# One-core attention and FFN block: GpSimd's eight bias additions go behind its last tile, a seventh tile goes to VectorE, and the head of the projection loads its biases later and warms TensorE

### What is the reference?

```python
x = x + tanh(g_xattn) * cross_attention(layernorm(x), ctx)      # 16 heads of 32, mask over keys
h = gelu(qlinear(layernorm(x), W1, b1))                         # 4096 tokens, 512 -> 2048
x = x + tanh(g_ffn) * qlinear(h, W2, b2)                        # 2048 -> 512

def qlinear(x, W, b):
    xq, sx, zx = affine_quantize(x)      # scale and zero point from the min and max of ALL of x
    wq, sw = sym_quantize(W)
    return einsum(xq - zx, wq) * (sx * sw) + b
```

### Which lines change?

GpSimd's eight additions of b2 all go behind its last tile. `EARLY` becomes 7, so that tile 6 is scaled by ScalarE and finished by VectorE, and GpSimd starts with tile 7. In the projection GpSimd issues its seven loads behind its constants and behind the first low part of the context (`cl_ready` 3), and waits for them at its end. ScalarE issues the load of bq behind the high part of Wv, with a semaphore of its own. TensorE runs 24 matmuls on the high part of Wk as soon as that is there; nothing reads their result.

```diff
@@ stage_project, GpSimd
-            for dst, src in rows:
-                pool.dma_start(dst[:], src, allow_slow_non_contiguous=True).then_inc(rows_in, 16)
             chain(nc.gpsimd.memset(k.q_rows[:], 0.0))
...
             pool.sem_inc(fill_done, 1)
-            pool.wait_ge(rows_in, 16 * len(rows))
             pool.wait_ge(cl_ready, 3)
+            for dst, src in rows:
+                pool.dma_start(dst[:], src, allow_slow_non_contiguous=True).then_inc(rows_in, 16)
...
             with pool.Fori(0, B - 1) as b:
                 for s in range(2):
                     parts(b + 1, s)
+            pool.wait_ge(rows_in, 16 * len(rows))
@@ TensorE
             pe.wait_ge(consts_done, 1)
+            pe.wait_ge(hi_done, 1)
+            keep_warm(nc, tp[0][:], k.wh[:, 0, 0, 0:P], k.wh[:, 0, 0], 24)
             pe.wait_ge(lo_done, 1)
@@ ScalarE
+                if head:
+                    act.wait_ge(q_cols_in, 16)
                 for e in range(4):
                     act.wait_ge(projected, OUT * (n + 2) + 9 + e)
...
-            for dst, src in ((k.bk, d["bk"]), (k.bq, d["bq"])):
-                act.dma_start(dst[:], src.rearrange("(c p) -> p c", p=P), allow_slow_non_contiguous=True).then_inc(cols_in, 16)
+            def column(dst, src, landed):
+                act.dma_start(dst[:], src.rearrange("(c p) -> p c", p=P), allow_slow_non_contiguous=True).then_inc(landed, 16)
+
+            column(k.bk, d["bk"], cols_in)
...
             high_weight(1)
-            act.wait_ge(cols_in, 32)
+            column(k.bq, d["bq"], q_cols_in)
+            act.wait_ge(cols_in, 16)
             chunk(0, 0, False, True)
@@ stage_up
-        EARLY = 6
+        EARLY = 7
@@ GpSimd, behind the three steps of tile i
-                if i == PER + 3:
-                    pool.wait_ge(first_scaled, EARLY)
-                    bias(0)
-                    bias(1)
-                elif i % 4 == 3 and i > PER + 3:
-                    pool.wait_ge(scaled, i - 4 - EARLY + 1)
-                    bias((i - 4) // 4)
+            pool.wait_ge(first_scaled, EARLY)
             pool.wait_ge(scaled, TILES - EARLY)
-            bias(TILES // 4 - 1)
+            for c in range(TILES // 4):
+                bias(c)
```

More of the change, by code:

```diff
@@ L114, in stage_project @@
         hi_done, lo_done, first_ch_ready = sem("weight_hi_done"), sem("weight_lo_done"), sem("first_ctx_hi_ready")
+        q_cols_in = sem("query_bias_cols_loaded")
         cols_in, gate_in, rows_in, mask_in = sem("bias_cols_loaded"), sem("gate_loaded"), sem("bias_rows_loaded"), sem("row_mask_loaded")
```

### What does the profiler show before the change?

One profiled execution on the slowest core, in us unless ns is written; L12 is line 12 of the kernel. 1 busy time (PEld: TensorE's weight loads), 2 busy tenths in 40 slices (PEclk: granted clock), 3 DMA queues, 4 the chain that ended last, 5 costly groups with the idle time before them and its releaser, 6 DMA issues. The chain is left out here.

```text
span 1507.5 us, 34548 instructions
## 1 busy us (share of the span) xinstructions
PE 1427.1 (95%) x14703; PEld 589.8 (39%) x14729; DVE 1255.6 (83%) x1303; ACT 906.4 (60%) x1068; POOL 907.2 (60%) x699
## 2 busy tenths in 40 slices
PE   5999999879999999999999999999989988998998
PEld 2444444323333333333333333333334433443443
DVE  5977777588898989898989898989837877999896
ACT  4333323236767776667676767777777777763554
POOL 6421111058888888888888888888874659920010
PEclk9999999999999999999999999999999999999999
DMA  9666555670353033303330333030028625651992
GB/s 306 180 226 201 174 192 184 174 180 26 72 147 84 28 77 91 82 25 80 92 82 24 82 92 82 22 83 20 16 81 284 218 101 210 248 196 35 358 332 84
DMA packets 123663, 198.74 MB, mean 132 GB/s; under 512 B 11765, under 2 KB 65013, under 8 KB 121985
## 3 DMA queue, kind: packets, MB, share of 16 engines
q1 hardware_dynamic: 114240, 178.30, 38.3%
q10 hardware_dynamic: 5856, 9.44, 1.9%
q0 software_dynamic: 3424, 8.95, 1.8%
HBM read 120.10 MB, written 68.16 MB: 125 GB/s over the span
## 5 line engine op out<-in xcount | busy, mean ns | idle before, releaser
L770 POOL TENSOR_TENSOR x<-x 128x512 f32<-128x512 f32 x512 | 662.7, 1309 | 137.7 <-ACT x L824 133.8
L859 DVE TENSOR_REDUCE row_max<-ring 128x1 f32<-128x1024 f32 x512 | 610.0, 1214 | 80.8 <-PE ring L669 77.7
L824 ACT ACTIVATE x<-ring 128x1024 f32<-128x1024 f32 x512 | 513.9, 1024 | 227.7 <-PE ring L731 226.1
L693 PE MATMUL o_acc<-x,v 128*32 128x512 f32 x2048 | 265.0, 592 | 3.2 <-ACT x L824 2.3
L731 PE MATMUL ring<-ffn_w_int 128*32 128x512 f16 x2560 | 195.2, 380 | 2.5 <-DVE row_max L859 0.3
L669 PE MATMUL ring<-ffn_w_int 128*32 128x512 f16 x2560 | 193.9, 379 | 0.5
L702 PE MATMUL sum_acc<-x,ones 128*32 128x512 f32 x1024 | 132.5, 592 | 1.4 <-POOL x L770 1.4
L669 PE MATMUL ring<-x 128*32 128x512 f16 x1536 | 119.7, 391 | 12.6 <-DVE row_max L859 8.3
L1300 PE MATMUL hid<-ffn_space,ffn_w_int 128*128 128x512 bf16 x499 | 119.6, 392 | 10.6 <-ACT ffn_space L1332 8.7
L731 PEld LDWEIGHTS ring<-ffn_w_int 128*32 128x32 f16 x2560 | 62.8, 96 | 152.9 <-DVE row_max L859 78.0
L731 PE MATMUL ring<-x 128*32 128x512 f16 x1536 | 115.7, 380 | 2.8 <-DVE row_max L859 1.2
(11 more groups left out here) (214 smaller groups left out, 2120.8 us busy)
## 6 DMA issues: line engine op xcount, KB each, us to landing
scratch_G<-gelu_kept SPq DMA_DIRECT2D x48, 512.0 KB, 2.6
gelu_kept<-scratch_G SPq DMA_DIRECT2D x16, 1024.0 KB, 6.4
x<-in_ctxT SPq DMA_DIRECT2D x8, 1024.0 KB, 7.1
x<-in_x SPq DMA_DIRECT2D x8, 1024.0 KB, 8.7
v<-scratch_V SPq DMA_DIRECT2D x16, 512.0 KB, 7.6
ffn_space<-scratch_G SPq DMA_DIRECT2D x8, 1024.0 KB, 7.0
scratch_V<-x SPq DMA_DIRECT2D x28, 256.0 KB, 3.2
out<-x POOLq DMA_DIRECT2D x7, 1024.0 KB, 6.1
```

The source lines that it names most:

```text
L693: last = nc.tensor.matmul(oacc[h * DK:(h + 1) * DK], v[buf][:, kt, h * DK:(h + 1) * DK], prob[:, s % 2, h, part], tile_position=(0, h * DK ...
L770: nc.gpsimd.tensor_tensor(pair[:, s % 2, h], prob[:, s % 2, h, 0], prob[:, s % 2, h, 1], ALU.add).then_inc(pair_done, 1)
L824: nc.scalar.activation(prob[:, s % 2, h], ring[slot][:], ACT.Exp, scale=SM_SCALE).then_inc(exp_done, 1)
L859: nc.vector.tensor_reduce(mraw[:, i:i + 1], ring[slot][:], AX.XY, ALU.max).then_inc(max_done, 1)
```

### How fast was the old version?

| | before |
|---|---|
| median of 3 executions | 1508.42 us (1507.07 to 1508.55) |
| profiled execution, own time | 1509.3 us |
| its span | 1507.5 us |
| granted TensorE clock, mean | 0.991 |
| TensorE busy | 1427.1 us, 95% |
| VectorE busy | 1255.6 us, 83% |
| ScalarE busy | 906.4 us, 60% |
| GpSimd busy | 907.2 us, 60% |

### What was predicted before the run?

TensorE and VectorE bound stage by stage: VectorE late in Up and in the head up to 71.91, TensorE behind 80 us. 1509.3 - 8.2 (Up) - 0.5 (head) = 1500.6, or 1499.7 against the median; range 1496.5 to 1503.0.

### Did it help?

New time over old: 0.994, so faster.

| | before | changed |
|---|---|---|
| median | 1508.39 us (1507.07 to 1508.55, 4 runs) | 1498.46 us (1497.16 to 1502.15, 4 runs) |
| profiled execution, own time | 1509.3 us | 1498.04 us |
| its span | 1507.5 us | 1496.2 us |
| granted TensorE clock, mean | 0.991 | 0.994 |

The account below looks back on a forecast made before the run.

Parts of the forecast that it names:

- The sum: Whole kernel: 8.2 us gained in Up and 0.5 in the projection's head, giving 1499.7 us against the median.
- the size of the mask's move: Projection's head: later bias loads bring the mask up to 2.6 us earlier than 29.12, with `keep` at 26 to 28.
- TensorE as the bound behind 80 us: Projection: no stall above 0.2 us found behind 80 us, so TensorE was taken as the bound there.
- the longer stall: Head, before chunk 1's third turn: TensorE's stall grows from 1.88 to at most 4.1 us; a clock fall costs 2.1.
- The additions: Up: moving GpSimd's additions removes TensorE's 5.28 us stall before tile 12 and 2.5 us of low clock, 7.8 in all.
- The cover: End of Up: VectorE's reductions hide the eight additions (36.2 us), ending by 1355.8 with 15 us to spare; overhang costs in full.
- Tile 6: Up: tile 6 moved to VectorE starts unit 0 earlier, 0.4 us gained, between 0.7 lost and 1.0 gained.
- the 2.2 of my sum: Head: VectorE's earlier start moves chunk 1's third turn from 71.91 to about 69.7, 2.2 us gained before the clock's loss.
- the first rival: Head's gain kept in full: mask early, clock holds, stall perhaps split in two; 2.7 us gained, 1497.5 us, chance 0.16.
- the 0.5 gained that I put in the sum: Head: 2.2 us gained less 2.1 lost to the clock, taken as 0.5 gained, between 2.7 gained and 2.0 lost.
- the head costs: Rival: slow warm-up or delayed mask leaves VectorE no gain, and TensorE's clock falls; 2.0 us lost, 1502.2 us, chance 0.14.
- The rivals in Up: Chiefly: stall only moved, something else such as an unstored slot holds unit 11 or the ring; 1503.6 us, chance 0.05.

Follow-up runs that it names:

- Up alone: Kernel before with only the changed Up stage (additions behind the last tile, tile 6 on VectorE), projection as before: 1499.80 us, ratio 0.9957.
- the additions alone: Kernel before with only the eight additions moved behind the last tile, EARLY still 6, projection as before: 1498.59 us, ratio 0.9953.
- twelve more additions: Changed kernel with six additions of b2 and six subtractions of it more behind GpSimd's eight at the end of Up: 1511.71 us, ratio 1.0038.
- the head alone: Kernel before with only the changed projection (late bias loads, late bq, 24 matmuls on Wk), Up as before: 1506.66 us, ratio 1.0008.
- the repeat: The changed kernel, unaltered, timed anew against the kernel before: 1500.34 us, ratio 0.9965.
- the first pairs: Changed kernel with units 8 to 11 of Up reduced in two runs of two in place of one of four: 1498.85 us, ratio 0.9960.
- the last run: Changed Up with the projection as before, units 6 to 19 reduced in runs of two and fours behind them: 1496.10 us, ratio 0.9937.

### Why the prediction came out as it did

**The sum: close, and in part by luck.** The forecast was 8.7 us, and the first comparison gave 8.6 by its ratio. The same kernel run again gave 5.3 (3.3 to 7.4), and the forecast lies outside that. Up gave about what the rows said, the head did not: two of its steps missed, the size of the mask's move and TensorE as the bound behind 80 us, and a third, the longer stall, came in some profiles and not in the first.

**The additions: right, in place and size.** The stall, its cause and its length were read from four timelines, and its two parts (5.28 of idle time, 2.5 of clock) were to give 7.8. The first long reduction came 8.29 us sooner within Up, 0.35 of it at unit 0, so 7.94. Up alone and the additions alone bear it out in the time, within their intervals: 0.9957 and 0.9953 of 1505.4 are 6.5 and 7.1 us. That this is somewhat less than 8.2 and 7.8 may have its reason in the profiles. Up in its old form took 166.34 and 166.47 us in two profiles with a stall of 5.28, but 165.38 and 165.20 in two others with a stall of 3.71 and 3.98, where the clock had fallen for 3.4 us at 1228 already and brought TensorE later to the turn. Against 158.06 the whole of Up is thus worth 7.1 to 8.4 from one execution to the next, and I took it from one near the upper end.

**The cover: right, with more to spare than I said.** I had bounded the end of the additions by 1355.8, 15 us ahead of the combining; it was 44.5, since GpSimd's last tile is done at 1287.4 when nothing stands among the tiles. The twelve more additions show the price beyond it as I gave it, one for one.

**Tile 6: right for this change, and its size depends on what else is changed.** Unit 0 came 0.35 us sooner against 0.4. Alone it is worth 2.9. The 0.4 stands in no time of a run: the profiles alone show it.

**The head: the step on the mask was mis-sized.** I had `keep` at 26 to 28 from a mask that comes up to 2.6 us earlier. It was at 22.8, without a wait (22.81 to 24.20 in the four other profiles of the new head), 6.3 earlier than in the one profile that I had and 3 to 4 earlier than in others of the old loads (25.69 to 26.78). Three things were off. The cost of the bias loads fell wholly behind the mask. The mask was also issued sooner: SyncE's issue of WoT, just ahead of it, took 7.75 us before and 3.30 now, so the mask's own began at 14.65 and at 9.75 (12.65 to 13.54 in the other profiles of the old loads, 9.60 to 10.06 in those of the late ones, the later loads without a warm-up included). I had counted what the loads take from the transfers and not what they do to the issues. And the profile of before was a late one: five profiles of the old head had the third turn at 71.91, 69.76, 69.82, 69.35 and 69.77. Against the last four the new head's third turn (69.19, 69.07, 69.75, 69.19, 69.59 in the first, the head alone, the repeat, the first pairs and the more additions) is only some 0.6 sooner by the medians, not the 2.2 of my sum. Against an early mask a second condition stood that I had not looked for: the normalised x waits for ScalarE's deviation too, and so gained 4.5 us (29.67 to 25.13) where `keep` gained 6.3.

**The head: TensorE isn't the only bound behind 80 us.** I had found no wait above 0.2 us there and taken TensorE for the bound. The two waits of before show that VectorE was close behind. In the changed profile five waits, 1.8 us in all, took part of the 2.72 us of lead, and 1.53 were left.

The rule on issuing engines that the prediction cited, from the Trainium skill's "DMA: Bandwidth & Descriptors", agrees with the windows: the late loads take their share from what is in flight (386 GB/s in the window from 10.5 to 16.5, 271 in that from 22.5 to 28.5). My use of it, that the mask might gain nothing, missed, since what was in flight then lay behind the mask.

**The head: the longer stall came in four profiles of five.** I gave it over 3 and at most 4.1 us, with a fall of the clock behind it. In the profile shown after the prediction it was 1.88 with the clock at 1.00, the case that I had for the first rival, two short stalls. Every other profile of the unaltered new head has the long one: 3.63, 3.56, 3.56 and 3.56, each with a fall of the clock. The fall, which I had at 2.1 us, cost 2.6 to 2.9 in three of them and 1.7 in the fourth, the pairs, by the time from the third turn to the fourth against 3.08. Taken together, attention starts at a median of 288.9 with the old head (five profiles) and of 290.6 with the new one (five). So the 0.5 gained that I put in the sum was 1.5 in the pair of profiles shown first, and a loss of 1.2 us by the ratio of the head alone, whose interval reaches from 0.5 gained to 3.0 lost. The rival "the head costs" describes the later runs, the first rival the first profile. What the sign is on the chip of the first comparison stays open: there the time fell by 9.9 us, and elsewhere by 5.1, and one profile of before with a late mask is not enough to say that the mask makes the difference.

**The rivals in Up.** No stall took the place of the one removed ahead of unit 11: no slot of the ring was late at 281 GB/s in the window of the changed kernel. TensorE's next wait, 1.64 us for ScalarE ahead of 1254.32, lies behind unit 11 and leaves VectorE's row without a gap. What took over the bound is the next wait in line, VectorE's 2.87 us for four finished units, and the last run shows what it is worth.

### What carries over to other kernels?

- When long filler work stands in the list of an engine that others wait for, put it behind the last thing that they wait for, and check the cover at the end: beyond it, it costs in full. Two edits that shorten the same stall don't add up; price each with the other made.
- A gain ahead of a wait that another engine sets is only stored as a longer wait. Gathered in one piece it can cost the clock besides: shorten the chain that ends the wait first.
- Fit the grain of a slower consumer's work to how far ahead its producer is: small pieces while it is close, large ones once it has pulled away.

### What did the runs show of the hardware that I had not expected?

- The same idle time of TensorE, 3.56 us in one piece and 1.70 + 1.88 in two, left the clock at 0.66 and at 1.00 in the windows from 66 to 76 us. In the other profiles a piece of 3.56 left it at 0.66 and at 0.83, and one of 2.71 at 1.00. The length of a stall alone doesn't decide it: ahead of unit 0 of Up TensorE stood 1.9 us in all fourteen profiles, and in four of them the eight matmuls behind took 3.1 to 3.4 us in place of 1.89.
- GpSimd held up VectorE in the head. VectorE's CAST of 128x512 took 0.43 us at 32.86, and 2.00 at 32.31 in the profile where GpSimd's CAST had started at 31.72 and ran to 34.03: it ended 0.28 us after that. The Trainium skill says, in "SBUF — State Buffer", section "Who interferes with whom", that GpSimd shares one pair of ports with VectorE, that a cast of VectorE's can take that pair too, and that whichever starts first has it for its whole instruction while the other is blocked; this pair of rows fits that. The page also says that a `tensor_reduce` never contends on this chip. The rows of Up agree: eight additions took 4.50 us each beside reductions that stood 4.33 us apart, as before.
- With identical code VectorE's first use of the mask, which waited for its landing in each of the five profiles of the old head, varied from 26.15 to 29.12 us, and the attention stage by 2.6 us. One profile of before can set a term wrong by more than the term.
